# One-hot tiles made five groups ahead of the sums instead of four, in a four-layer graph kernel

## The chip, the cores and the metric

The kernel runs on one core of a Trainium2 chip. The metric is the device time of one execution in microseconds (us); lower is better.

## What is computed

A graph has 3125 nodes with 64 features and 103125 edges, sorted by their destination node. Four layers run one after the other; each gathers the features of every edge's source node, turns them into a message, reduces the messages by destination, and normalises the nodes (`_layernorm`). Cut to what differs between the layers:

```python
# layer 0: attention with two heads over (x[src] + edge_attr_64) @ W
ft = jax.ops.segment_sum(h_edge * alpha[..., None], dst, num_segments=N)
# layer 1: four Gaussian weights g per edge
msg = h[:, k, :][src] * g[:, k:k + 1]
rst = rst + jax.ops.segment_sum(msg, dst, num_segments=N)
# layer 2: maximum of scaled neighbours
s = jax.ops.segment_max(f[src] * w, dst, num_segments=num_nodes)
# layer 3: attention with one head
out = jax.ops.segment_sum(alpha[:, None] * h[src], dst, num_segments=n)
```

## The kernel before, in words

The edges are padded to 128 partitions of 810 columns, and the columns are cut into NG = 45 groups of G = 18. Every layer walks through its 45 groups. For one group it needs the source features of 128 x 18 edges in a slot of `ring` (five slots, U = 5), and it gets them in two ways.

- GP[l] of the 18 columns (13 in layer 0, 11 in the others) are gathered on the POOL queue, one indirect DMA for each column (`gather_group`, line 521). The indices of group g + 5 are loaded on SP's queue (`load_indices`, line 371) when the slot of group g has come free (`slot_free`).
- The other C[l] columns (5, and 7 in the others) are fetched by TensorE. With node number = 5 * quotient + remainder, SP's queue loads a row of quotients of the group into `srow16` (`load_srow`, line 385). VectorE compares it with a partition's node numbers and so makes five one-hot tiles in bf16 (`hot_tile`, line 1047, the instruction at line 1050). TensorE multiplies them by the node features, which are split into three bf16 parts (`fetch`, line 756, matmuls at line 768): 15 matmuls for each column, of 320 elements. VectorE then copies out of PSUM the one of five remainders that each edge wants (`pick`, line 1067: a copy at line 1074 and four predicated copies at line 1075).

The seven columns are fetched in two halves q (`PARTS`: four columns and three, so 60 and 45 matmuls), and each half has its own PSUM banks, without a second buffer. So `fetch(g, q)` waits until `pick` has emptied the same half of group g - 1 (`filled`), and the first half also waits for the one-hot tiles of group g (`hot_ready`):

```python
if q == 0:
    pe.wait_ge(hot_ready[l], g + 1)
if g:
    pe.wait_ge(filled[l], fills(g - 1, q))
```

The order on VectorE is written out by hand. While it adds up group g (18 dependent sums, at line 1191 in layers 0 and 3, 1284 in layer 1, 1216 in layer 2), `fetch_steps` (line 1142) puts other work between the sums: behind sum j = 0, 2, 4, 6, 8 one of the five picks of the first half of group g + 3, behind j = 1, 3, 5, 7, 9 one of the five one-hot tiles of group g + 4, behind j = 10 to 14 the picks of the second half of group g + 3. The work starts with `wait_hot`, which waits for the quotients and for TensorE to have fetched the group that used the tile's place before: both one-hot tiles and rows of quotients have three places (HR = 3). `LATE` moves some of the last picks to later groups. `first_fills` (line 1225) does the start of a layer: tiles of groups 0 to 2, picks of group 0, tiles of group 3, and picks of groups 1 and 2. The line `load_srow(l, U)` stands ahead of SP's loop, in which each turn loads the indices of group g + 5, the quotients of group g + 6 and stores the finished rows of group g (`store_rows`).

What else a group takes: layer 0 adds edge features (`add_bond`, line 1107) and computes dot products on TensorE (`turn`, `dots`); layer 1 multiplies the rows on ScalarE (`multiply_rows`, line 640) and VectorE (`multiply_first`, line 1267); layer 3 computes logits on VectorE (line 1122 on) and weighs rows on ScalarE.

Of the kernel before, what the change touches and what calls it, by code (L numbers as in the profile page):

```python
# [36 lines left out]
U = 5  # L37
NG = J // G
# [14 lines left out]
NT = 5  # L53
# [4 lines left out]
LATE = [{}, {40: None, 41: 43, 42: 44}, {40: None, 41: 43, 42: None, 43: 44}, {40: None, 41: 43, 42: 44}]  # L58
# [5 lines left out]
class Step:  # L64
# [13 lines left out]
    def link(self, ins):  # L78
        self.need(self.mark(ins))


def gnn(nc, x, src, src_t, dst, attr3, attr64, w0, attn_l, attn_r, gamma, beta,
        w1, mu, inv_sigma, bias1, w3, att_src, att_dst, bias3, out):
    with ExitStack() as ctx:
# [41 lines left out]
        def hot_shape(l):  # L126

            return (C[l], P + 2) if l == 0 else (1, C[l] * P)
# [5 lines left out]
        def hot(l, g):  # L134

            rows, pitch = hot_shape(l)
            n = NT * rows * pitch // 2
            i = g % HR
            space, o = wz[:, :, :].rearrange("p a c -> p (a c)"), i * n
            if l and i == 2:  # L140
                space, o = before_loops if l == 1 else spare_big[:, :, :].rearrange("p a c -> p (a c)"), 0
            return space[0:NP, o:o + n].bitcast(BF16).rearrange("p (a c e) -> p a c e", a=NT, c=rows)
# [21 lines left out]
        def srow16(l, g):  # L164

            n = C[l] * P // 2
            o = g % HR * n
            return xw[:, :, :].rearrange("p k f -> p (k f)")[:, o:o + n].bitcast(I16)
# [167 lines left out]
        for l in range(4):  # L336
            BATCH0.append(BATCHES[-1][-1][1] if BATCHES else 0)
            BATCHES.append([])
            n = BATCH0[-1]
# [13 lines left out]
        def loads(l, g):  # L353

            return 16 * (IT * l + g // U + 1)
# [14 lines left out]
        def _(sp):  # L370
            def load_indices(l, g):
                s = g % U
                sp.wait_ge(slot_free[l], g + 1)
                sp.dma_start(idx[:, s, :], src.rearrange("(p j) -> p j", j=J)[:, g * G:(g + 1) * G]
                             ).then_inc(idx_loaded[s], 16)
                if l == 0:
                    sp.dma_start(bond[:, s, :],
                                 attr64.rearrange("(p j) f -> p (j f)", j=J)[:, g * (G * D):(g + 1) * (G * D)]
                                 ).then_inc(bond_loaded[s], 16)

            def store_rows(l, g):
                sp.wait_ge(scanned[l], 2 * g + 3 if l == 0 else g + 2)
                sp.dma_start(run_store(l, g), row_slot(l, g)).then_inc(row_stored[l][g % U], 16)

            def load_srow(l, g):

                if g >= NG:
                    return
                if g >= HR:
                    sp.wait_ge(hot_ready[l], g - HR + 1)  # L390
                sp.dma_start(srow16(l, g), quot_tab[g * G + GP[l]:(g + 1) * G, :].rearrange("c e -> (c e)")
                             .partition_broadcast(NP)).then_inc(srow_loaded[g % U], 16)
# [38 lines left out]
            def store_er():  # L431
                sp.dma_start(er_tab.rearrange("(p k) h -> p k h", k=NK), er_n[:, :, :]).then_inc(ern_stored, 16)

            def load_er(n):
                sp.wait_ge(er_put, 16 * NK * n)
                sp.dma_start(er_raw, er_edges[0:EP, :].rearrange("(p j) h -> p j h", j=J)).then_inc(er_loaded, 16)
# [13 lines left out]
            for l in range(4):  # L450
                if l > 0:
                    for g in range(U):
                        load_indices(l, g)
                    if l == 3:
                        sp.wait_ge(ern_ready, 2)
                        store_er()
                else:
                    sp.wait_ge(quot_stored, 16)
                sp.wait_ge(split_ready[l], 1)
                for g in range(HR):  # L460
                    load_srow(l, g)
                if l == 3:
                    load_er(2)
                for g in range(HR, U):
                    load_srow(l, g)
                if l == 0:
                    load_er(1)
                load_srow(l, U)
                for g in range(NG):
                    if g + U < NG:  # L470
                        load_indices(l, g + U)
                    load_srow(l, g + U + 1)
                    store_rows(l, g)
                for c, (b0, b1) in enumerate(CHUNKS):
                    sp.wait_ge(x_ready, l * len(CHUNKS) + c + 1)
                    to = x_tab[l + 1] if l < 3 else out
                    sp.dma_start(to.rearrange("(p k) f -> p k f", k=NK)[:, b0:b1, :],
                                 (xt if l == 1 else xs)[:, b0:b1, :]).then_inc(x_stored if l < 3 else out_stored, 16)
# [422 lines left out]
        def _(dve):  # L901
# [61 lines left out]
            for b in range(NB):  # L963
                ins = v.tensor_scalar(place[:, b, :, :], rest.rearrange("p (g j) -> p g j", j=G)[:, :, G - CM:G],
                                      float(b), None, ALU.is_equal)
# [81 lines left out]
            def hot_tile(l, g, a):  # L1047

                rows = hot_shape(l)[0]
                return v.tensor_scalar(hot(l, g)[:, a, :, 0:C[l] * P // rows],  # L1050
                                       srow16(l, g).rearrange("n (c e) -> n c e", c=rows),
                                       nid5[:, a:a + 1], None, ALU.is_equal)

            def wait_hot(l, g):

                dve.wait_ge(srow_loaded[g % U], loads(l, g))
                if g >= HR:
                    dve.wait_ge(fetched[l][1], g - HR + 1)

            def make_hot(l, g):  # L1060

                wait_hot(l, g)
                for a in range(NT):
                    ins = hot_tile(l, g, a)
                ins.then_inc(hot_ready[l], 1)

            def pick(l, s, q, b):

                c0, c1 = PARTS[l][q]
                n = c1 - c0  # L1070
                to = ring[:, s, GP[l] + c0:GP[l] + c1, 0:D]
                of = ps[:, BANK0[l][q]:BANK0[l][q] + n, b * D:(b + 1) * D]
                if b == 0:
                    return v.tensor_copy(to, of)  # L1074
                return v.copy_predicated(to, mask[:, s, b, c0:c1].rearrange("p (c a) -> p c a", a=1)  # L1075
                                         .broadcast_to([P, n, D]), of)

            def wait_fill(l, g, q):

                dve.wait_ge(mask_ready[l], g + 1)  # L1080
                dve.wait_ge(fetched[l][q], g + 1)
                dve.wait_ge(slot_free[l], g + 1)

            def fill(l, g, q):

                wait_fill(l, g, q)
                for b in range(NB - 1):
                    link(pick(l, g % U, q, b))
                    v.nop(nofuse=True)
                pick(l, g % U, q, NB - 1).then_inc(filled[l], 1)  # L1090
# [50 lines left out]

            def fetch_steps(l, g):

                g3, g4 = LATE[l].get(g, g + 3), g + 4
                fills_three = g3 is not None and g3 < NG
                hot_four = g4 < NG
                picked = None

                if hot_four:
                    wait_hot(l, g4)  # L1150
                if fills_three:
                    wait_fill(l, g3, 0)

                def at(j):

                    nonlocal picked
                    if j < 2 * NT and j % 2 and hot_four:
                        ins = hot_tile(l, g4, j // 2)
                        if j // 2 == NT - 1:
                            ins.then_inc(hot_ready[l], 1)  # L1160
                    q, b = (0, j // 2) if j < 2 * NB else (1, j - 2 * NB)
                    if fills_three and b < NB and (q or j % 2 == 0):
                        if b == 0 and q:
                            wait_fill(l, g3, 1)
                        elif b:
                            step.need(picked)
                            v.nop(nofuse=True)
                        ins = pick(l, g3 % U, q, b)
                        if b < NB - 1:
                            picked = step.mark(ins)  # L1170
                        else:
                            ins.then_inc(filled[l], 1)

                return at
# [50 lines left out]
            def first_fills(l, n):  # L1225

                for g in range(3):
                    make_hot(l, g)
                fill(l, 0, 0)
                fill(l, 0, 1)  # L1230
                make_hot(l, 3)
                for g in range(1, n):
                    fill(l, g, 0)
                    fill(l, g, 1)

# [341 lines left out]
```

## Time and profile before

| | |
|---|---|
| time, median of three runs | 3410.73 us (3409.43 to 3413.14) |
| the profiled execution: own time, span | 3393.39 us, 3391.6 us |
| granted TensorE clock, mean | 0.913 |
| busy: TensorE (PE), VectorE (DVE), POOL, ScalarE (ACT) | 82%, 74%, 67%, 40% |
| groups of layers 0, 1, 2, 3 | about 123 to 875, 1003 to 1760, 1867 to 2531, 2614 to 3306 us |

PE is the matmul array, PEld its weight loads. Rows are stamped in microseconds from the start of the span. In a timeline, what stands in brackets is how long the engine was idle before the row and what released it. "L1050" is line 1050 of the kernel. A row of several instructions (x105) is a run of equal ones on one engine; a matmul's end is modelled, so that starts are the firmer numbers.

### The profile page before, as it was taken

How to read it: one execution, taken by the hardware profiler on the slowest of the kernel's cores; microseconds unless marked ns; L12 is line 12 of the kernel's file. 1: busy time of each engine (PE TensorE's matmuls, PEld its weight loads, DVE VectorE, ACT ScalarE, POOL GpSimd, SP SyncE). 2: the span in 40 equal slices, each digit the busy share in tenths (PEclk: the TensorE clock that was granted, in tenths of full speed). 3: DMA queues.
4: the chain of work that ended last, by engine and by line, in shares of the span. 5: the costliest groups of instructions: out<-in, count | busy, mean ns of one | idle time of the engine just before them, and what ended most of it. 6: DMA issues, size and time to landing. Idle time of an engine off the chain costs nothing.

```text
span 3391.6 us, 58388 instructions
## 1 busy us (share of the span) xinstructions
PE 2781.9 (82%) x19376; PEld 2018.1 (60%) x19376; DVE 2514.4 (74%) x8030; ACT 1363.4 (40%) x5553; POOL 2276.6 (67%) x2256
## 2 busy tenths in 40 slices
PE   2499888888539888888855999999982899999983
PEld 1377666666436666666635666666662566666763
DVE  6589888888666888877884466666675588888886
ACT  1267666666407787777771000000000133233332
POOL 6777777777437666666624777777756777777743
PEclk9999888999659999999985999999995999999995
DMA  8145444444213555555543233333331233333321
GB/s 218 38 129 166 143 141 138 147 136 141 92 41 90 183 190 175 182 173 172 181 175 89 57 79 79 84 84 76 82 90 29 61 80 87 85 78 86 86 66 41
DMA packets 169190, 379.02 MB, mean 112 GB/s; under 512 B 77699, under 2 KB 102515, under 8 KB 157238
## 3 DMA queue, kind: packets, MB, share of 16 engines
q1 hardware_dynamic: 87782, 290.46, 23.2%
q0 software_dynamic: 81104, 84.82, 14.1%
q8 instruction: 152, 2.49, 0.3%
q14 instruction: 152, 1.25, 0.1%
HBM read 155.32 MB, written 219.59 MB: 111 GB/s over the span
## 4 chain that ended last, share of the span: by engine, by line
PE 27%; DVE 17%; issue 7%; POOL 3%; DMA 1%; DVEq 0%; ACT 0%; SPq 0%; POOLq 0%
PE ps L768 27%; DVE ring_big L1075 4%; DVE rows_big L1191 3%; DVE rows_big L1216 2%; POOL rows_big L555 2%; DVE rows_big L1284 2%; DVE wz L1050 1%; DVE spare_big L1284 1%; POOL er_edges L532 1%; DVE spare_big L1050 1%; DVE ring_big L1074 0%; DMA xw<-quot_tab 0%; DMA rows_big<-run_tab,end_i 0%; PE ps L883 0%; DMA run_tab<-spare_big 0%
## 5 line engine op out<-in xcount | busy, mean ns | idle before, releaser
L521 POOL DMA_INDIRECT ring_big<-x_tab,idx x1485 | 1451.2, 977 | 652.2 <-issue 423.5
L768 PE MATMUL ps<-gauss,wz 125*128 125x320 bf16 x6300 | 871.9, 301 | 104.6 <-DVE wz L1050 103.6
L768 PEld LDWEIGHTS ps<-gauss,wz 125*128 125x128 bf16 x6300 | 613.9, 98 | 361.6 <-issue 81.8
L521 POOL DMA_INDIRECT ring_big<-in_x,idx x585 | 593.3, 1014 | 180.6 <-issue 178.0
L768 PE MATMUL ps<-spare_big,wz 125*128 125x320 bf16 x3375 | 516.1, 316 | 100.7 <-DVE wz L1050 100.7
L1075 DVE COPY_PREDICATED ring_big<-mask,ps 128x192 f32<-128x192 uint8 (+2 forms) x1440 | 548.1, 381 | 11.4 <-DVE rows_big L1191 0.6
L1191 DVE SCALAR_TENSOR_TENSOR rows_big<-rows_big,wexp 128x65 f32<-128x65 f32 x1860 | 467.0, 278 | 85.8 <-issue 74.1
L768 PE MATMUL ps<-er_mx,wz 125*128 125x320 bf16 x3150 | 444.8, 304 | 84.9 <-DVE wz L1050 84.9
L768 PEld LDWEIGHTS ps<-spare_big,wz 125*128 125x128 bf16 x3375 | 346.7, 104 | 251.7 <-issue 81.4
L620 ACT ACTIVATE rows_big<-ring_big,wexp 128x64 f32<-128x64 f32 x1890 | 462.3, 335 | 0.0
L768 PE MATMUL ps<-gauss,spare_big 125*128 125x320 bf16 x3150 | 436.8, 301 | 25.0 <-DVE ring_big L1075 16.0
L640 ACT ACTIVATE rows_big<-ring_big,gauss 128x64 f32<-128x64 f32 x1620 | 390.0, 333 | 130.7 <-DMA run_tab<-rows_big 100.5
L768 PEld LDWEIGHTS ps<-er_mx,wz 125*128 125x128 bf16 x3150 | 310.6, 99 | 218.8 <-DVE wz L1050 61.0
L768 PEld LDWEIGHTS ps<-gauss,spare_big 125*128 125x128 bf16 x3150 | 307.2, 98 | 154.1 <-DVE spare_big L1050 17.1
L1216 DVE SCALAR_TENSOR_TENSOR rows_big<-rows_big,neg,ring_big 128x64 f32<-128x64 f32 x810 | 224.0, 276 | 225.8 <-PE ps L768 220.1
L1050 DVE TENSOR_SCALAR wz<-xw,nid 125x896 bf16<-125x896 int16 (+1 forms) x675 | 344.8, 518 | 36.3 <-DMA xw<-quot_tab 36.3
L609 ACT ACTIVATE wexp<-wexp_in 128x72 f32<-128x72 f32 (+1 forms) x90 | 22.4, 248 | 723.5 <-DVE wexp_in L1139 723.5
L596 ACT COPY mask<-place 128x35 uint8<-128x35 uint8 (+1 forms) x180 | 36.9, 211 | 631.8 <-DVE ring_big L1075 590.2
L1284 DVE SCALAR_TENSOR_TENSOR rows_big<-rows_big,keep 128x256 f32<-128x256 f32 x525 | 250.5, 477 | 44.9 <-DVEq L1275 36.3
L555 POOL DMA_INDIRECT rows_big<-run_tab,end_i x100 | 128.0, 1280 | 205.9 <-DMA run_tab<-spare_big 100.1
L768 PE MATMUL ps<-er_mx,ring_big 125*128 125x320 bf16 x1575 | 223.9, 305 | 36.0 <-DVE ring_big L1050 25.4
L640 ACT ACTIVATE spare_big<-ring_big,gauss 128x64 f32<-128x64 f32 x810 | 195.0, 334 | 60.0 <-DMA run_tab<-spare_big 48.2
(261 smaller groups left out, 2293.9 us busy)
## 6 DMA issues: line engine op xcount, KB each, us to landing
run_tab<-rows_big SPq DMA_DIRECT2D x30, 2304.0 KB, 7.6
run_tab<-rows_big SPq DMA_DIRECT2D x30, 1188.0 KB, 4.4
run_tab<-spare_big SPq DMA_DIRECT2D x15, 2304.0 KB, 7.6
xw<-quot_tab SPq DMA_DIRECT2D x135, 218.8 KB
run_tab<-rows_big SPq DMA_DIRECT2D x45, 594.0 KB, 3.1
rows_big<-in_edge_attr SPq DMA_DIRECT2D x45, 576.0 KB, 4.2
run_tab<-rows_big SPq DMA_DIRECT2D x45, 576.0 KB, 5.8
ring_big<-x_tab,idx POOLq DMA_INDIRECT x1485
```

The costliest lines, as they stand in the source:

```text
L521: nc.gpsimd.indirect_dma_start(ring[:, s, j, 0:D], None, x_tab[l], bass.IndirectOffsetOnAxis(ap=idx[:, s, j:j + 1], axis=0)).then_inc(gath ...
L532: nc.gpsimd.indirect_dma_start(er_edges, bass.IndirectOffsetOnAxis(ap=put_i[:, k:k + 1], axis=0), er_n[:, k, :], None).then_inc(er_put, 16)
L555: nc.gpsimd.indirect_dma_start(ends[:, k * ROWW[l]:(k + 1) * ROWW[l]], None, run_tab[l], bass.IndirectOffsetOnAxis(ap=end_i[:, k:k + 1], a ...
L596: nc.scalar.copy(mask[:, g % U, :, 0:C[l]], place[:, :, g, CM - C[l]:CM]).then_inc(mask_ready[l], 1)
L620: ins = nc.scalar.activation(rows[:, j, h * 66:h * 66 + D], ring[:, s, j, :], ACT.Copy, scale=wexp[:, s, 0, h, j:j + 1])
L640: ins = nc.scalar.activation(rows[:, j, k * D:(k + 1) * D], ring[:, s, j, :], ACT.Copy, scale=gauss[:, k, g * G + j:g * G + j + 1])
L768: last = nc.tensor.matmul(ps[:, BANK0[l][q] + c - c0, 0:NB * D], hot_column(l, g, a, c), split(l)[:, t, a * NB:(a + 1) * NB, :].rearrange( ...
L1050: return v.tensor_scalar(hot(l, g)[:, a, :, 0:C[l] * P // rows], srow16(l, g).rearrange("n (c e) -> n c e", c=rows), nid5[:, a:a + 1], Non ...
L1075: return v.copy_predicated(to, mask[:, s, b, c0:c1].rearrange("p (c a) -> p c a", a=1) .broadcast_to([P, n, D]), of)
L1191: ins = v.scalar_tensor_tensor(rows[:, j, c0:c1], back[:, G - 1, c0:c1] if j == 0 else rows[:, j - 1, c0:c1], wexp[:, s, 1, h, j:j + 1], r ...
L1216: ins = v.scalar_tensor_tensor(rows[:, j, :], back[:, G - 1, :] if j == 0 else rows[:, j - 1, :], neg[:, g * G + j:g * G + j + 1], ring[:, ...
L1284: ins = v.scalar_tensor_tensor(rows[:, j, :], back[:, G - 1, :] if j == 0 else rows[:, j - 1, :], keep[:, g * G + j:g * G + j + 1], rows[: ...
```

## The change

The tiles of group g + 5 are made beside the sums of group g, where those of g + 4 were. For that, the tiles of group 4 are made at the start of the layer, between the picks of groups 1 and 2, and each row of quotients is loaded one turn of SP's loop earlier.

```diff
                 load_srow(l, U)
+                load_srow(l, U + 1)
                 for g in range(NG):
                     if g + U < NG:
                         load_indices(l, g + U)
-                    load_srow(l, g + U + 1)
+                    load_srow(l, g + U + 2)
                     store_rows(l, g)
...
-                g3, g4 = LATE[l].get(g, g + 3), g + 4
+                g3, g5 = LATE[l].get(g, g + 3), g + 5
                 fills_three = g3 is not None and g3 < NG
-                hot_four = g4 < NG
+                hot_five = g5 < NG
                 picked = None
 
-                if hot_four:
-                    wait_hot(l, g4)
+                if hot_five:
+                    wait_hot(l, g5)
...
-                    if j < 2 * NT and j % 2 and hot_four:
-                        ins = hot_tile(l, g4, j // 2)
+                    if j < 2 * NT and j % 2 and hot_five:
+                        ins = hot_tile(l, g5, j // 2)
...
                 make_hot(l, 3)
-                for g in range(1, n):
+                fill(l, 1, 0)
+                fill(l, 1, 1)
+                make_hot(l, 4)
+                for g in range(2, n):
                     fill(l, g, 0)
                     fill(l, g, 1)
```

## Rows read from the trace of the kernel before

**Rows 1.** Busy time in the steady stretches of layers 1, 2, 3 and 0.
```profile
core 0: us, PE busy (x) PEld busy (x) DVE busy (x) ACT busy (x) POOL busy (x), PEclk, DMA share, GB/s
1064.00:1720.00 656.00, 580.34 (x4112) 404.92 (x4113) 534.53 (x1374) 510.64 (x2143) 442.62 (x435) 0.98 0.52 177
1940.00:2516.00 576.00, 562.55 (x4100) 397.40 (x4097) 362.74 (x1307) 8.02 (x36) 409.11 (x430) 1.00 0.32 82
2705.00:3266.00 561.00, 547.74 (x3986) 386.74 (x3987) 487.60 (x1557) 188.85 (x836) 416.14 (x436) 1.00 0.32 83
123.00:875.00 752.00, 656.65 (x4563) 493.52 (x4563) 624.38 (x2538) 455.69 (x1851) 577.98 (x572) 0.91 0.44 134
```

**Rows 2.** Waits in layer 1, 1060 to 1745 us: total us, times, longest.
```profile
POOL ring_big L521 <- DMA idx<-in_src: 92.7, 38, 4.2
...
PE ps L768 <- DVE wz L1050: 52.1, 27, 2.2
PE ps L768 <- DVE ring_big L1050: 25.4, 13, 2.3
```

**Rows 3.** Timeline of PE in layer 1: one row is one group.
```profile
1064.12 16.11 PE L768 MATMUL ps<-er_mx,wz 125*128 125x320 bf16 x105 [1.92 <-DVE wz L1050]
...
1114.94 14.44 PE L768 MATMUL ps<-er_mx,wz 125*128 125x320 bf16 x105 [1.90 <-DVE wz L1050]
1131.29 14.44 PE L768 MATMUL ps<-er_mx,ring_big 125*128 125x320 bf16 x105 [1.90 <-DVE ring_big L1050]
```

**Rows 4.** Timeline of all engines in layer 1, end of a step's first half.
```profile
1481.68 1.19 POOL L521 DMA_INDIRECT ring_big<-x_tab,idx  x1 [0.30 <-issue]
...
1496.81 0.44 DVE L1075 COPY_PREDICATED ring_big<-mask,ps 128x256 f32<-128x256 uint8 x1
...
1497.54 0.45 DVE L1050 TENSOR_SCALAR wz<-xw,nid 125x896 bf16<-125x896 int16 x1
...
1498.05 16.11 PE L768 MATMUL ps<-er_mx,wz 125*128 125x320 bf16 x105 [1.91 <-DVE wz L1050]
```

**Rows 5.** Chain that ended last, layer 1's last group: start, us, what.
```profile
1742.22 0.45 DVE ring_big L1075
...
1742.80 10.67 PE ps L768 x60
```

**Rows 6.** Timeline of PE in layer 2: one row is one group.
```profile
1940.97 14.44 PE L768 MATMUL ps<-gauss,spare_big 125*128 125x320 bf16 x105 [0.42 <-DVE spare_big L1050]
...
2413.89 14.44 PE L768 MATMUL ps<-gauss,wz 125*128 125x320 bf16 x105 [0.58 <-DVE wz L1050]
2428.26 14.44 PE L768 MATMUL ps<-gauss,spare_big 125*128 125x320 bf16 x105
...
2516.32 14.42 PE L768 MATMUL ps<-gauss,spare_big 125*128 125x320 bf16 x105 [0.20 <-DVE ring_big L1075]
```

**Rows 7.** Timeline of PE in layer 3: one row is one group, x210 two.
```profile
2705.16 14.44 PE L768 MATMUL ps<-gauss,spare_big 125*128 125x320 bf16 x105 [0.42 <-DVE spare_big L1050]
...
3252.35 28.95 PE L768 MATMUL ps<-gauss,wz 125*128 125x320 bf16 x210
```

**Rows 8.** Timeline of all engines in layer 3, end of a step's first half.
```profile
2854.24 0.43 DVE L1075 COPY_PREDICATED ring_big<-mask,ps 128x256 f32<-128x256 uint8 x1
...
2854.77 0.61 DVE L1050 TENSOR_SCALAR wz<-xw,nid 125x896 bf16<-125x896 int16 x1
...
2855.43 14.44 PE L768 MATMUL ps<-gauss,wz 125*128 125x320 bf16 x105 [0.59 <-DVE wz L1050]
```

**Rows 9.** Groups of POOL, layer 0's stretch, then layer 2's: count, busy, mean ns, idle.
```profile
L521 POOL DMA_INDIRECT ring_big<-in_x,idx x559 | 564.1, 1009 | 170.4 <-issue 170.4
...
L521 POOL DMA_INDIRECT ring_big<-x_tab,idx x430 | 409.7, 953 | 167.2 <-issue 120.1 <-DMA idx<-in_src 47.1
```

**Rows 10.** Timeline of DVE at the start of layer 1.
```profile
1021.66 2.03 DVE L1050 TENSOR_SCALAR wz<-xw,nid 125x896 bf16<-125x896 int16 x5
...
1041.92 0.42 DVE L1074 COPY ring_big<-ps 128x256 f32<-128x256 f32 x1 [5.89 <-PE ps L768]
```

## The prediction, made blind

> **What bounds the kernel now.** I read the busy time by stage first, because the four layers have different limits. TensorE is busy 580 of 656 us in layer 1, 563 of 576 in layer 2 and 548 of 561 in layer 3 [rows 1]: full in two layers, with a tenth to spare in one. Layer 0 is another case. There POOL issues 559 gathers at 1.009 us, and all of its idle time, 170.4 us, is the 0.30 us that lies between one gather and the next; no gather waits for anything [rows 9]. 564 + 170 us fill the stretch, together with a few scatters. So layer 0 takes as long as POOL's list of gathers.
>
> In layer 1 I then read what PE waits for. The first matmul of 40 groups (27 + 13) waited for a one-hot tile, 77.5 us in all [rows 2]. The timeline of PE shows how even this is: a group starts every 16.35 us, its 105 matmuls take 14.44, and 1.90 us ahead of it belong to line 1050 [rows 3]. In nine of these 40 groups the matmuls take 16.11 us instead, 1.67 more, as in the first row shown: after the idle time a few of them ran at the low clock (1.2 GHz of 2.4; the stretch's granted clock is 0.98 [rows 1]).
>
> Last I looked at one such start on all engines. The fifth pick of the first half ends at 1496.81 + 0.44 = 1497.25, then a sum and the fifth one-hot tile follow, which ends at 1497.99, and PE starts at 1498.05 [rows 4]. PE needs two things for the next group: the emptied PSUM half (the pick) and the tile. The tile comes last, by 0.74 us. So the loop that sets layer 1's pace is: 60 matmuls of the first half, then VectorE's sums j = 0 to 9 with five picks and five tiles, then the next 60 matmuls. The 45 matmuls of the second half lie beside VectorE's part and end earlier.
>
> Layers 2 and 3 have the same loop with shorter sums, and it is just longer than PE's own work. Between 2705.16 and 2855.43 ten groups start, 15.03 us apart [rows 7, 8]; two groups with no wait between them start 2428.26 - 2413.89 = 14.37 us apart [rows 6], which is the floor for PE at the full clock.
>
> **The change part by part.** No instruction is added or removed: 225 tiles in a layer, 45 loads of quotients, the same sums and picks. What moves is which group's tiles stand between the sums.
>
> *The wait on the tile (layer 1).* At step g the tiles made are now those of group g + 5, so group g + 4's are a whole step old when PE asks for them. What is late next is the fifth pick. Where PE waits for a pick, it starts 1742.80 - (1742.22 + 0.45) = 0.13 us after the pick's end [rows 5]. In the step shown this gives 1497.25 + 0.13 = 1497.38 in place of 1498.05, so 0.67 us, rounded; the first four tiles still stand ahead of that pick and are not saved. 40 starts x 0.67 = 26.8 us. The new pace of 15.68 us stays above PE's 14.37, and the work behind the fifth pick on VectorE (a sum, a tile, second half) only moves into time in which VectorE waits for the next 60 matmuls. Bounds: 0 if another wait stands at the same place, 0.74 x 40 = 30 if a pick releases PE as fast as a tile does.
>
> *The clock dips (layer 1).* Nine dips cost 9 x 1.67 = 15.0 us. PE's idle time shrinks from 1.90 to about 1.23 us. At the 0.4 to 0.6 us of layers 2 and 3 the granted clock of the stretch is 1.00 [rows 1, 6, 7], at 1.90 a quarter of the groups dip; 1.23 lies halfway, so I take half, 7.5 us. Ends: 0 and 15. The Trainium skill (TensorE: Matmul & The Clock Gate, "What's actually happening") has the low clock as the resting state which activity lifts; read strictly, a busier array would lose all nine, and the sum would be 7.5 us larger.
>
> *Layers 2 and 3.* In the step shown the fifth pick ends at 2854.67, PE could start at 2854.80 instead of 2855.43: 0.63 us [rows 8]. 15.03 - 0.63 = 14.40, almost exactly the floor of 14.37, so I take 14.40 as the new pace. Layer 2 has 39 intervals from 1940.97 to 2516.32, mean 14.75 [rows 6]: 39 x 0.35 = 13.8 us. Layer 3 has 37 from 2705.16 to 3252.35, mean 14.79 [rows 7]: 37 x 0.39 = 14.4 us. Ends: 0, and 2.3 us more at the floor.
>
> *Layer 0.* The tiles there too come a step earlier, but POOL's gathers are in a row from beginning to end [rows 9]: 0 us. Ends: the gathers' surplus over the 0.953 us of layer 2, 559 x 0.056 = 31 us, stems from other work beside them, which stays the same; I let it move by 10 us either way.
>
> *The last groups.* Step 40 made group 44's tiles and now makes none. It does no picks either, so its five tiles of 0.45 us [rows 4] lay between sums that nothing else filled. Partly overlapped, about 1.5 us in each of layers 1 and 3: 3 us (0 to 4.5).
>
> *What the start pays.* Five tiles, 2.03 us, now stand between the picks of groups 1 and 2. They wait for quotients (loaded with the first five rows) and for group 1's fetch, which the pick ahead of them has awaited already. Queued behind them is the pick of group 2, and behind that PE's group 3. VectorE waited 5.89 us there for PE [rows 10], which covers them: 0 us. Without cover it would be 2 us in each layer, 8 in all.
>
> *SP's queue.* The extra load ahead of the loop waits for the tiles of group 3; behind it stand the indices of group 5, which wait for step 0 anyway. In the loop, the load at turn g waits for the tiles of g + 4, now made in step g - 1, as before those of g + 3 were. Its bytes and its place, between the indices and the store, are the same: 0 us.
>
> *The reused place.* With three places, the tiles of g + 5 overwrite those of g + 2. The new wait at the head of a step is for the second half of group g + 2, which PE ran before the first half of g + 3 that the same step waits for: 0 us.
>
> Sum: 26.8 + 7.5 + 13.8 + 14.4 + 3 = 65.5 us. The profiled execution would go from 3393.4 to 3327.9. The median of the runs shown lies 17.3 us above it; I take the sum off the median: 3410.7 - 65.5 = 3345.2 us.
>
> **Rivals.**
> *A. Layers 2 and 3 stay as they are*, since the pick is no earlier than PE's floor or POOL becomes the limit. For: POOL's gathers need 11 x (0.953 + 0.30) = 13.8 us in a group [rows 9], only 0.6 below the new pace. Against: POOL waited 47.1 us for indices in layer 2, so it has slack. Time: 3410.7 - 37.3 = 3373.4.
>
> *B. More dips, not fewer.* If all 40 starts dipped in layer 1, 31 more would cost 51.8 and the 7.5 would not come: 3345.2 + 59.3 = 3404.5. Against: layers 2 and 3 with shorter waits have none.
>
> *C. The tile is not what PE waits for*, so the change doesn't do what it says; the releaser is inferred. Then only the 3 us of the tails remain: 3407.7. Against: PE starts 0.06 us after the tile's end in both steps shown [rows 4, 8].
>
> *D. Slower: gathers and tiles collide in layers 2 and 3.* In one row of layer 1 a gather takes 1.19 us [rows 4], where layer 2's mean is 0.953 [rows 9], and the tile takes 0.61 instead of 0.45 when POOL is busy beside it [rows 4, 8]; one of the two loses time. If at the new pace every gather lost, POOL would need 11 x 1.49 = 16.4 us in a group: nothing gained in layer 1, and (16.4 - 14.77) x 76 = 124 us lost in layers 2 and 3: 3535. It decides from a mean spacing of 14.77 / 11 = 1.34 us on, against 1.25 now; with layer 1's saving kept, the whole is slower from 1.39 on. Against: in layer 2 the mean gather is 0.953, so there the tile pays. The Trainium skill (SBUF — State Buffer, "Who interferes with whom") says that such a copy-like instruction can hold a port that GpSimd shares, and that the other then blocks fully; if five tiles of 0.45 us each blocked gathers, POOL would need 13.8 + 2.25 = 16.0 us, and the time would be near 3490. The trace has the collision, but with 0.16 to 0.24 us, not with a whole tile.
>
> **How the numbers follow.** The forecast has 0.76, A 0.12, B 0.03, C 0.04, D 0.05. About 0.2% (6.8 us) is what a measurement of this kernel can tell from no change. Faster by more: the forecast and A, 0.88. Within it: B and C, 0.07. Slower: D, 0.05. The range goes up to A's 3374. Downward it takes all dips (7.5), the floor (2.3), and the 17.3 us by which the median exceeds the profiled execution, in case they are dips that go too: 3345.2 - 27.1 = 3318.
>
> **What would show it.** Right: in layer 1, groups 15.7 us apart, idle 1.2 us, released by line 1075 instead of 1050, and fewer groups of 16.11 us; in layers 2 and 3, 14.4 us apart with next to no idle time; layer 0 as long as before. Wrong: a new wait at the head of a step, on quotients or on group g + 2; POOL without waits for indices and with longer gathers; idle time of 1.9 us still ahead of each group; a second group's pick late at the start of a layer.

## The result, and the profile after

The kernel became **faster, and by more than the range allowed**: median 3309.06 us (3307.70 to 3319.07, four runs) against 3410.08 us (3407.87 to 3413.14, four runs) of the kernel before beside it, a ratio of 0.9709 with a 95% interval of 0.9689 to 0.9730. The forecast was 3345.2 us, the lower end of the range 3318. The profiled execution of after is the slowest of its four: 3319.07 us, span 3317.2. So there are two comparisons: 101.0 us less by the medians, 74.4 us less between the two profiled spans (3391.6 to 3317.2). From line 469 on, line numbers are one higher or more: 768 became 769, 1050 became 1051, 1075 became 1076.

First the line of busy times of the page of after, then its steady stretches of layers 1, 2 and 3 (columns as in [rows 1]):

```profile
PE 2744.6 (83%) x19376; PEld 2016.1 (61%) x19376; DVE 2504.1 (75%) x8030; ACT 1365.5 (41%) x5553; POOL 2296.7 (69%) x2256
```

```profile
core 0: us, PE busy (x) PEld busy (x) DVE busy (x) ACT busy (x) POOL busy (x), PEclk, DMA share, GB/s
1071.00:1684.00 613.00, 562.43 (x4096) 397.86 (x4095) 533.16 (x1366) 507.59 (x2131) 447.54 (x433) 1.00 0.56 189
1905.00:2463.00 558.00, 557.82 (x4102) 400.61 (x4101) 355.98 (x1304) 8.01 (x36) 412.77 (x431) 1.00 0.33 84
2650.00:3180.00 530.00, 529.81 (x3893) 379.79 (x3891) 472.28 (x1519) 183.88 (x814) 401.75 (x420) 1.00 0.31 86
```

In layers 2 and 3 PE is now busy in all but 0.2 us of the stretch, where it was idle for some 13 us [rows 1]. In layer 1 the same 39 steps take 613 us instead of 654, and PE's own busy time has fallen too, by 18 us for nearly as many matmuls: the granted clock is 1.00 where it was 0.98.

What waits in layer 1 of after (1060 to 1700 us: total us, times, longest), and PE's timeline there, one row a group:

```profile
PE ps L769 <- DVE ring_big L1076: 51.8, 40, 1.7
POOL ring_big L522 <- DMA idx<-in_src: 42.3, 28, 3.3
```

```profile
1070.87 14.42 PE L769 MATMUL ps<-er_mx,wz 125*128 125x320 bf16 x105 [1.27 <-DVE ring_big L1076]
1086.55 14.42 PE L769 MATMUL ps<-er_mx,ring_big 125*128 125x320 bf16 x105 [1.25 <-DVE ring_big L1076]
...
1683.92 14.42 PE L769 MATMUL ps<-er_mx,wz 125*128 125x320 bf16 x105 [1.26 <-DVE ring_big L1076]
1708.01 15.73 PE L769 MATMUL ps<-er_mx,ring_big 125*128 125x320 bf16 x105 [9.67 <-DVE ring_big L1076]
```

All 40 starts now wait for line 1076, the pick, where they waited for the tile [rows 2]: mostly 1.26 us instead of 1.90, and a group starts every 15.68 us where the wait has this length (15.72 in the mean of 39). No group between 1070.87 and 1683.92 takes 16.11 us; only the last one, behind 9.67 us of idle time, is long. One start on all engines:

```profile
1085.96 0.44 DVE L1076 COPY_PREDICATED ring_big<-mask,ps 128x256 f32<-128x256 uint8 x1
1086.29 0.48 DVE L1288 SCALAR_TENSOR_TENSOR rows_big<-rows_big,keep 128x256 f32<-128x256 f32 x1
1086.55 14.42 PE L769 MATMUL ps<-er_mx,ring_big 125*128 125x320 bf16 x105 [1.25 <-DVE ring_big L1076]
1086.69 0.45 DVE L1051 TENSOR_SCALAR wz<-xw,nid 125x896 bf16<-125x896 int16 x1
```

The pick ends at 1086.40 and PE starts 0.15 us later; the fifth tile, which PE used to await [rows 4], now begins after PE has. In layers 2 and 3 the timeline has no brackets left, that is, it shows no idle time:

```profile
1905.58 14.43 PE L769 MATMUL ps<-gauss,spare_big 125*128 125x320 bf16 x105
1919.84 28.88 PE L769 MATMUL ps<-gauss,wz 125*128 125x320 bf16 x210
...
2462.94 14.43 PE L769 MATMUL ps<-gauss,spare_big 125*128 125x320 bf16 x105
...
2650.31 14.43 PE L769 MATMUL ps<-gauss,spare_big 125*128 125x320 bf16 x105
...
3179.50 28.68 PE L769 MATMUL ps<-gauss,wz 125*128 125x320 bf16 x210
```

Layer 2 has 39 intervals from 1905.58 to 2462.94, 14.29 us each (14.75 before [rows 6]); layer 3 has 37 from 2650.31 to 3179.50, 14.30 (14.79 before [rows 7]). POOL's groups in layer 2, as in [rows 9]:

```profile
L522 POOL DMA_INDIRECT ring_big<-x_tab,idx x434 | 416.3, 959 | 146.4 <-issue 124.7 <-DMA idx<-in_src 21.8
```

A gather takes 0.959 us as it did (0.953), and POOL's wait for indices shrank from 47.1 to 21.8 us: the faster steps took up its slack.

**Where the time went between the two profiled executions.** I take each layer from its first fetch. The first fetch of layer 1 starts at 1003.16 us before and at 1010.52 after: 7.4 us lost in layer 0. From there to the end of the span it is 2388.4 before and 2306.7 after, 81.7 us less. Its parts, measured as the forecast had them:

| term | forecast | measured | from |
|---|---|---|---|
| layer 1, wait on the tile | 26.8 | 25.6 | 39 steps from group 4 to 43: 653.6 to 613.05 us, less the dips |
| layer 1, clock dips | 7.5 | 15.0 | nine groups of 16.11 us, none left |
| layer 2 | 13.8 | 18.0 | 39 intervals |
| layer 3 | 14.4 | 18.0 | 37 intervals |
| starts and last groups | 3 | 5.1 | the rest of 81.7 |
| layer 0 | 0 | -7.4 | start of layer 1 |

That a group of 16.11 us runs partly at the low clock shows in the granted clock of before (PEclk; columns as in [rows 1]): first a group of 14.44 us, then the first 4 us of the group that starts at 1498.05 [rows 4], then its rest:

```profile
1098.00:1114.00 16.00, 14.44 (x105) 10.19 (x105) 13.29 (x35) 12.87 (x56) 12.14 (x12) 1.00 0.58 187
1498.00:1502.00 4.00, 3.96 (x17) 2.31 (x18) 3.96 (x12) 4.00 (x18) 3.22 (x3) 0.57 0.17 29
1502.00:1516.00 14.00, 12.15 (x90) 8.51 (x88) 9.65 (x25) 10.87 (x47) 8.99 (x9) 1.00 0.58 207
```

Behind its gap of 1.91 us, this group was granted 0.57 of the full clock in its first 4 us, so mostly the low level of 1.2 GHz, and 1.00 after that.

That leaves two questions for the runs: whether layer 0's 7.4 us belong to the change, and where the other 27 us between the medians come from.

### The profile page after: what moved, and what is told of

It is laid out like the page before. It is cut to its first block, busy times and chain, and to the rows that moved or that the text cites. A ratio compares the mean times of both kernels' runs of the same rounds, so it can differ in the third digit from the quotient of the medians.

```text
span 3317.2 us, 58388 instructions
## 1 busy us (share of the span) xinstructions
PE 2744.6 (83%) x19376; PEld 2016.1 (61%) x19376; DVE 2504.1 (75%) x8030; ACT 1365.5 (41%) x5553; POOL 2296.7 (69%) x2256
## 3 DMA queue, kind: packets, MB, share of 16 engines
q14 instruction: 152, 1.25, 0.1%
## 4 chain that ended last, share of the span: by engine, by line
PE 49%; POOL 23%; DVE 13%; issue 9%; DMA 3%; ACT 1%; DVEq 0%; SPq 0%; POOLq 0%; ACTq 0%
PE ps L769 49%; POOL ring_big L522 18%; DVE rows_big L1288 4%; POOL rows_big L556 3%; DVE ring_big L1076 2%; POOL er_edges L533 2%; DVE spare_big L1288 2%; DMA rows_big<-dst_rows,bound_i 1%; DVE rows_big L1192 1%; DMA xw<-quot_tab 1%; DMA rows_big<-run_tab,end_i 0%; DVE wz L1051 0%; DMA run_tab<-spare_big 0%; PE ps L884 0%; ACT spare_big L621 0%
## 5 line engine op out<-in xcount | busy, mean ns | idle before, releaser
L769 PEld LDWEIGHTS ps<-gauss,wz 125*128 125x128 bf16 x6300 | 617.8, 98 | 334.2 <-issue 92.2
L522 POOL DMA_INDIRECT ring_big<-in_x,idx x585 | 600.7, 1027 | 180.3 <-issue 178.0
L769 PE MATMUL ps<-spare_big,wz 125*128 125x320 bf16 x3375 | 502.1, 310 | 85.3 <-DVE wz L1051 82.7
L769 PE MATMUL ps<-er_mx,wz 125*128 125x320 bf16 x3150 | 434.4, 300 | 68.1 <-DVE ring_big L1076 35.2
L1051 DVE TENSOR_SCALAR wz<-xw,nid 125x896 bf16<-125x896 int16 (+1 forms) x675 | 338.1, 510 | 36.4 <-DMA xw<-quot_tab 36.4
```

Of the source, the lines that this page charges most:

```text
L522: nc.gpsimd.indirect_dma_start(ring[:, s, j, 0:D], None, x_tab[l], bass.IndirectOffsetOnAxis(ap=idx[:, s, j:j + 1], axis=0)).then_inc(gath ...
L769: last = nc.tensor.matmul(ps[:, BANK0[l][q] + c - c0, 0:NB * D], hot_column(l, g, a, c), split(l)[:, t, a * NB:(a + 1) * NB, :].rearrange( ...
```

## The experiments

The first four ran on one chip, e5 to e8 on another, e9 and e10 on a third, e11 and e12 on a fourth. Each time stands beside that of the kernel before on the same chip.

**e1 and e2: both kernels once more,** with no edit.

> The kernel before, unchanged, for a second trace. The timed runs of before lie 17 us above its profiled execution (3410 against 3393). Theory (clock dips): this execution takes about 3410 us and shows about 19 groups of 16.1 us in layer 1 instead of 9 (10 x 1.67 = 17 us), the rest as in the first trace. Rival (POOL in layer 0): about 9 such groups again, and layer 0 some 17 us longer, by longer gathers.

> The changed kernel, unchanged, for a second trace. The profiled execution (3319 us) lies 10 us above the other three runs. Theory: about 3308 us, layer 1 again without a group of 16.1 us, and layer 0 about 10 us shorter, by shorter gathers. Rival: layer 0 as long as in the first trace and the 10 us from layers 1 to 3.

Measured: 3402.35 and 3316.91 us. Their first fetch of layer 1 starts at 1013.56 and 1008.99 us: before lies 10 us later than in its first profile, so an unchanged kernel moves there by more than the 7.4 us in question. Behind that point e1 takes 2386.9 us with nine dips, e2 2306.1 with none, within 1.5 us of the first pair (2388.4 and 2306.7). From e1 to e2 the span shrinks by 85.4 us: 4.6 up to the first fetch of layer 1, 43.2 in layer 1, 17.9 in layer 2, 20.2 in layer 3, -0.5 between. So e1 came out as its rival had it, with nine dips and a longer layer 0, though at 3402 us and not 3410. e2 has no dips, as expected, but its layer 0 is only 1.5 us shorter than in the first trace, and it took 3317 us, not 3308.

**e3, e4, e5: the change in some layers alone.** `AHEAD` is [4, 5, 4, 4] in e3, [4, 4, 5, 5] in e4, [5, 4, 4, 4] in e5; the start of a layer and the loads of quotients go with it.

```diff
+AHEAD = [4, 5, 4, 4]
...
-                g3, g5 = LATE[l].get(g, g + 3), g + 5
+                g3, g5 = LATE[l].get(g, g + 3), g + AHEAD[l]
```

> Five groups ahead in layer 1 alone, four in the others. Theory (the wait on the tile and the dips behind it): groups of layer 1 15.7 us apart, no group of 16.1 us, and 27 us for the wait plus 15 to 32 us for the dips, so 3351 to 3368 us; layers 2 and 3 as before at 14.75 and 14.79. Rival (the dips stay, as they depend on the run and not on the wait): 3383.

> Five groups ahead in layers 2 and 3, four in layers 0 and 1. Theory: groups 14.3 us apart in both, 36 us less, so 3374 us; layer 1 as before with 16.3 us and its dips. Rival (part of the gain seen in layers 2 and 3 comes from layer 1's different end): 3382, which is the 28 us that the prediction's terms give.

> Five groups ahead in layer 0 alone. Theory (layer 0 takes as long as its gathers, and their length varies by chance between executions, by some 10 us): no difference that the rounds can tell, 0.997 to 1.003 of before. Rival (earlier tiles change what the gathers collide with and shorten them, which is the part of the 101 us that the runs of one layer group each, 40 and 42, leave open): 10 to 20 us faster, 0.994 to 0.997.

Measured:

| | time | before beside it | ratio |
|---|---|---|---|
| e3, layer 1 | 3359.53 (6 runs) | 3399.73 (11 runs) | 0.9879 [0.9858, 0.9901] |
| e4, layers 2 and 3 | 3357.59 (6 runs) | the same | 0.9872 [0.9850, 0.9894] |
| e5, layer 0 | 3386.38 (12 runs) | 3384.95 (17 runs) | 1.0000 [0.9989, 1.0011] |

So 40 us come from layer 1 (34 to 48 by the interval), 42 us (36 to 51) from layers 2 and 3 together, and nothing from layer 0. e3's saving lies at the low end of the 42 to 59 us that its theory added up, e4's above the 36 expected; the savings of both rivals, 27 and 28 us, lie outside the intervals. PE's timelines show where. A group in layer 1 of e3; one in layer 1 of e4 and two in its layer 2:

```profile
1095.95 14.42 PE L771 MATMUL ps<-er_mx,ring_big 125*128 125x320 bf16 x105 [1.26 <-DVE ring_big L1078]
```

```profile
1096.00 14.44 PE L771 MATMUL ps<-er_mx,ring_big 125*128 125x320 bf16 x105 [2.05 <-DVE ring_big L1053]
...
1918.17 28.69 PE L771 MATMUL ps<-gauss,wz 125*128 125x320 bf16 x210
```

e3 waits for the pick (line 1078 there), e4 still for the tile (line 1053). The number of dips differs although nothing in layer 1 was touched: e4 has five, e5 four.

**e6: the kernel after, timed on the second chip,** with no edit.

> The changed kernel against before, both on this chip. Theory (the parts add up, layer 0 gives nothing): 40 + 42 = 82 us, a ratio of 0.976. Rival (layer 0 gives the rest): 101 us, 0.970.

Measured: 3311.71 us (3301.26 to 3316.37, five runs) against 3384.95, a ratio of 0.9778 [0.9759, 0.9797]. After takes as long as in the first comparison; it is the kernel before that runs 25 us shorter here. Behind layer 1's start e6 takes 2305.5 us. In e5, which behind layer 0 is the kernel before, that part takes 2378.2 us with its four dips: 72.7 us more, which is the 73 us measured. So the parts add up, as the theory had it.

**e7 and e8: idle time given back.** In layer 1 the fifth tile is made once more (e7) or twice more (e8) ahead of the fifth pick, which waits for it. The pick still releases PE; only the gap grows.

```diff
                     if fills_three and b < NB and (q or j % 2 == 0):
...
+                        for _ in range(1 if l == 1 and hot_five and (q, b) == (0, NB - 1) else 0):
+                            link(hot_tile(l, g5, NT - 1))
                         ins = pick(l, g3 % U, q, b)
```

> The changed kernel with one tile of layer 1 made once more, ahead of the fifth pick of the first half, and waited for. It lengthens PE's idle time ahead of a group from 1.26 to about 1.8 us, with PE waiting for a pick. Theory (the dips hang on the length of the idle time): groups of layer 1 about 16.25 us apart, 21 us more, and some 3 to 9 groups of 16.1 us again, 5 to 15 us. Rival (the dips hung on the release by a tile, not on the idle time): 21 us and none of them.

> The same with two extra tiles: idle time about 2.35 us. Theory: groups about 16.8 us apart, 43 us more, and more dips than the 9 of before, so 15 us or more on top. Rival: 43 us and no dip.

Measured: e7 3337.60 us (ratio 0.9861 [0.9842, 0.9879]), 26 us above e6; e8 3367.31 us (0.9942 [0.9922, 0.9962]), 56 us above e6. Behind layer 1's start the profiles show 21.1 and 56.8 us more than e6. PE's timeline in layer 1 of e7, then of e8:

```profile
1083.47 14.42 PE L769 MATMUL ps<-er_mx,ring_big 125*128 125x320 bf16 x105 [1.74 <-DVE ring_big L1076]
...
1521.16 16.10 PE L769 MATMUL ps<-er_mx,ring_big 125*128 125x320 bf16 x105 [1.95 <-DVE ring_big L1076]
```

```profile
1151.80 14.42 PE L769 MATMUL ps<-er_mx,wz 125*128 125x320 bf16 x105 [2.23 <-DVE ring_big L1076]
1168.44 16.10 PE L769 MATMUL ps<-er_mx,wz 125*128 125x320 bf16 x105 [2.23 <-DVE ring_big L1076]
```

In e7 the gap is 1.73 to 1.98 us, and one of the 40 groups dips, fewer than the 3 to 9 expected; in e8 it is 2.2 to 2.6, and nine dip, as many as in the first profile of before and not more. In both, PE is released by the pick, so a dip doesn't need the wait on the tile; the dips came back with the idle time. The two rows of e8 also show that equal gaps, 2.23 us, can end with a dip or without one.

**e9 and e10: the tiles behind all picks.** On top of the change, the five tiles of a step stand behind the sums j = 13 to 17, so that no tile is left between the picks of the first half; in layer 1 (e9), or in layers 1 to 3 (e10).

```diff
+TILES_LAST = [0, 1, 0, 0]
...
-                    if j < 2 * NT and j % 2 and hot_five:
-                        ins = hot_tile(l, g5, j // 2)
-                        if j // 2 == NT - 1:
+                    a = j - (G - NT) if TILES_LAST[l] else j // 2 if j < 2 * NT and j % 2 else -1
+                    if a >= 0 and hot_five:
+                        ins = hot_tile(l, g5, a)
+                        if a == NT - 1:
```

> Five groups ahead, and in layer 1 the five tiles stand behind sums 13 to 17 instead of 1 to 9, behind the picks of the first half. Theory (the first half on VectorE between two fetches still sets layer 1's pace, and each of its four tiles that lie ahead of the fifth pick costs about 0.24 us there): 0.96 us less in each of 40 groups, 14.7 us apart, idle time 0.3 us, so 38 us less than the changed kernel, about 3273 us. Rival (POOL, whose gathers in layer 1 take 11 x 1.34 = 14.7 us, or the next group's start on VectorE becomes the bound first): 15.2 us apart or more, less than 20 us.

> The same in layers 1, 2 and 3. Theory (layers 2 and 3 are at PE's own pace, 14.3 us): no difference to the kernel with the tiles last in layer 1 alone, within 5 us. Rival (VectorE in layer 3, whose second half is followed by the logits, ends later than PE's first half): layer 3 slower by 0.3 us or more in a group, 13 us or more.

Measured: e9 3275.87 us (3271.00 to 3281.90) and e10 3271.35 (3266.12 to 3285.09), against 3388.13 of before beside them: ratios of 0.9666 [0.9653, 0.9679] and 0.9666 [0.9649, 0.9684]. **Both beat before and after**; e6's ratio of 0.9778 would be 3312.9 on this chip, so e9 gains about 37 us more. The stretch of layer 1 in e9, two groups of its timeline, and its waits of 1080 to 1600 us:

```profile
1080.00:1600.00 520.00, 507.71 (x3698) 359.15 (x3697) 501.70 (x1233) 457.71 (x1920) 382.92 (x390) 1.00 0.60 203
```

```profile
1292.27 14.42 PE L770 MATMUL ps<-er_mx,wz 125*128 125x320 bf16 x105 [0.30 <-DVE ring_big L1077]
1307.01 14.42 PE L770 MATMUL ps<-er_mx,ring_big 125*128 125x320 bf16 x105 [0.32 <-DVE ring_big L1077]
```

```profile
POOL ring_big L523 <- DMA idx<-in_src: 25.8, 24, 2.3
PE ps L770 <- DVE ring_big L1077: 12.3, 35, 0.6
```

A group starts every 14.77 us, 0.95 less than in after; over 39 intervals that is 37 us. PE still waits for the pick, now mostly 0.3 to 0.4 us (at most 0.65), and VectorE is busy 96% of the stretch: the next limit is close on both engines. e10 adds nothing to e9, since layers 2 and 3 were already at PE's own pace.

**e11 and e12: the kernel before, twice more,** with no edit, to see what an execution of about 3410 us does with its time.

> The kernel before once more, to see what its spread between executions (3378 to 3413 us so far) is made of. Theory: the time behind the start of layer 1 is 2378 us plus 1.67 us for each group of 16.1 us beyond four (2388 with nine), and all the rest of the spread is the start of layer 1, 1003 to 1019 us so far. An execution of 3410 us would then start layer 1 near 1020 us. Rival: an execution of 3410 us has its layer 1 start near 1010 us and ten more groups of 16.1 us than the nine.

> The same again, for a further execution: theory and rival as in the run ahead of it.

Measured: 3408.39 and 3410.00 us. PE's timeline at the start of layer 1 in e11, in e12 and, for comparison, in e6:

```profile
1008.90 31.21 PE L768 MATMUL ps<-er_mx,wz 125*128 125x320 bf16 x210 [32.45 <-DVE wz L1050]
...
1070.71 16.11 PE L768 MATMUL ps<-er_mx,wz 125*128 125x320 bf16 x105 [2.08 <-DVE wz L1050]
```

```profile
1016.17 30.60 PE L768 MATMUL ps<-er_mx,wz 125*128 125x320 bf16 x210 [32.44 <-DVE wz L1050]
```

```profile
1002.50 31.33 PE L769 MATMUL ps<-er_mx,wz 125*128 125x320 bf16 x210 [32.48 <-DVE wz L1051]
```

e11 has 15 groups of 16.11 us in layer 1 and takes 2397.7 us behind its start; e12 has 13, and 2392.0. The profile on which the forecast stood had nine and 2388.4. The first half of the theory holds: 2378 us plus 1.67 for each dip beyond four gives all these times to within about 2 us. The second half doesn't: neither execution starts layer 1 near 1020 us. So these two have more dips than the others, and a start of layer 1 that is 6 and 13 us later than in the first profile (1003.16). Neither alone is the cause. Against e6 (span 3308.0), e11 (3406.6) loses 6.4 us up to layer 1's start and 92.2 behind it; e12 (3408.2) loses 13.7 and 86.5. That is the 101 us of the first comparison to within a few us, though from other chips.

## Why the prediction was right and wrong

**Right: the mechanism, in every layer.** PE in layer 1 waited for the fifth tile, and now waits for the fifth pick, with 1.26 us (forecast 1.23) and a pace of 15.68 us (15.68), 15.72 in the mean. A step gained 0.66 us where 0.67 was forecast. Layer 0 gives nothing (e5). Nothing came of the waits that cost 0 in the sum, the extra load on SP's queue, the reused place and the five tiles at the start: e3 and e4 gain where they change, and no new wait stands in their stead. From the first fetch of layer 1 to that of group 4 it is 60.96 us before and 60.35 after, so the five tiles at the start cost nothing there.

**The rivals fell.** A (layers 2 and 3 stay): e4 alone gives 42 us. B (more dips): none in the 160 starts of after, e2, e3 and e6. C (the tile isn't what PE waits for): the releaser changed to line 1076 at all 40 starts. D (gathers and tiles collide): the mean gather of layer 2 went from 0.953 to 0.959 us and POOL still waits for indices. The Trainium skill (SBUF — State Buffer, "Who interferes with whom") has the later of two instructions that need the shared port fully blocked by the earlier one; in layers 1 to 3 of before and after no gather of the steady stretches takes over 1.28 us, 0.34 more than the usual 0.94 and less than a tile of 0.45 us. In layer 0 single gathers take up to 2.3 us, and what holds them isn't shown.

**Wrong: the size, in three steps.** The sum was 65.5 us, the profiled execution gave 81.7 behind layer 0. Of the 36.1 us between forecast and measured median, the terms behind layer 0 are 16.2 by this pair of executions; the other 20 lie in the third step.

The first is *the clock dips*, taken at half, 7.5 us; 15.0 came. The step "1.23 lies halfway, so I take half" read the number of dips as if it fell in proportion to the gap. The runs show another form. Idle time ahead of a group in layer 1, and dips among its 40 starts:

| idle time, us | kernels | dips |
|---|---|---|
| 0.29 to 0.65 | e9, e10 | 0, 0 |
| 1.25, single ones up to 1.8 | after, e2, e3, e6 | 0, 0, 0, 0 |
| 1.73 to 1.98 | e7 | 1 |
| 1.90 to 2.3 | before, e1, e4, e5, e11, e12 | 9, 9, 5, 4, 15, 13 |
| 2.2 to 2.6 | e8 | 9 |

Behind a gap of about 1.26 us none of the 160 groups dipped; in one kernel with a gap three quarters of the way from there to before's, one of 40 did. On the chip of e5 to e8 the counts rise with the gap: 0 (e6), 1 (e7), 4 (e5), 9 (e8). At the gap of before they differ between chips, with 15 and 13 on that of e11 and e12 and 4 on that of e5, and on one chip, with 9 in e1 and 5 in e4. No run tells a part of the chip from chance here. The Trainium skill (TensorE: Matmul & The Clock Gate, "What's actually happening") has the low clock as the resting state that activity lifts. The prediction's strict reading of it, that a busier array loses all nine, agrees with these runs: none in 160.

The second is *layers 2 and 3*, 28.2 us forecast and 36.0 measured. The step that failed is the "floor" of 14.37 us: it was read between a group that began behind a wait and one that didn't, and the pace without idle time is 14.29 to 14.30 in after. The trace of before had a faster interval right behind the one that I took, 2428.26 [rows 6] to 2442.53, 14.27 us:

```profile
2442.53 28.79 PE L768 MATMUL ps<-gauss,wz 125*128 125x320 bf16 x210
```

The pick must also come earlier than the 14.40 I worked out from one step, since PE no longer waits for it. Part of that may be the tiles, whose median in layer 2 fell from 0.589 to 0.454 us (the mean only from 0.547 to 0.516 by the groups of VectorE); with no idle time shown on PE, the trace of after can't show how much.

The third is *the step from the profiled execution to the median*. I took the sum off the median and left its 17.3 us above the profiled execution as they were; they were in the range alone. In e11 and e12, executions of that length, the dips number 15 and 13, so 22 to 25 us go with them, not 15. That the timed executions of the first comparison had as many is inferred; they have no trace. The rest is layer 0: the first fetch of layer 1 starts anywhere from 998.3 (e10) to 1019.2 us (e3), whichever kernel runs. The extremes among the gathers of layer 0 (POOL's groups over the whole span) are e10's and e3's:

```profile
L523 POOL DMA_INDIRECT ring_big<-in_x,idx x585 | 589.0, 1007 | 180.1 <-issue 178.0 <-DMA idx<-in_src 2.1
```

```profile
L524 POOL DMA_INDIRECT ring_big<-in_x,idx x585 | 608.1, 1039 | 180.2 <-issue 178.0 <-DMA idx<-in_src 2.2
```

The same 585 gathers take 19 us more in one execution than in the other, and layer 1 starts 21 us later. The first two profiles fit: the gathers are busy 593.3 us before and 600.7 after, and layer 1 starts 7.4 us later. Behind layer 0 the kernel after takes 2305.5 to 2306.7 us in its three profiles, so their spread is layer 0's. The forecast's range, put as a gain, was 37 to 93 us: the 73 us of e6's chip lie in it, the 101 us of the first comparison don't, and the difference is how the kernel before ran. **Two things stay open**: why the number of dips varies from 4 to 15 at one and the same gap (the chip, or chance), and why the gathers of layer 0 vary. That the three executions of after at 3308 us also had an early start of layer 1 is inferred from e6; they have no trace.

## What to carry to other kernels

Where two engines take turns, look for work that one of them does just before it releases the other, and move it a whole step earlier; then look whether it can leave the stretch between release and release altogether, which here was worth another 37 us (e9). A gap on TensorE costs more than its own length if groups behind it run partly at the low clock, so price a gap together with that tail. And before a term is sized from one trace, look at how much the same stretch varies between executions: here layers 1 to 3 as before took 2378 to 2398 us in five profiles (e5 among them), and those of after 2305.5 to 2306.7 in three.

## What the runs showed that I had not expected

Equal gaps of 1.9 us ahead of equal groups left 4 to 15 dips of 1.67 us in 40, and e7's gap, mostly 0.16 us shorter than before's, left one. The median of a one-hot tile in layer 2 fell by 0.13 us (the mean by 0.03), though not one instruction on POOL or VectorE was added or removed; in the steps shown of layer 1 it is 0.45 us in both kernels. And the mean gather of layer 0 varied from 1.007 to 1.039 us between executions of code that is the same there in all but the tiles' places, with the 0.30 us between gathers unchanged (178.0 us in both rows above).
